# First tiles loaded in pieces, and transposes on TensorE in four-byte words

## What was changed

Tiles 0 to 4 of x are loaded in four pieces of 1024 columns with a semaphore each, and their statistics wait piece by piece. The normalisation of every tile is done in two halves. The transposes read the bf16 tile as f32 words of two numbers, with an f32 identity (`id32`, loaded by SyncE's queue): 16 transposes per tile in place of 32, and ScalarE's copy takes the two numbers apart by its access pattern. Since each word holds two neighbouring features, the host packs the rows of all projection weights in that order. `value` waits for each quarter of the tile, and the order of `turn` and `value` for the first tiles is another. The gate is written as interleaved pairs (`yft`), turned by two f32 transposes per unit on TensorE into the upper half of PSUM bank 7, and copied by ScalarE into `yc`; the 64 DMA transposes go. In the last head the gates are projected one step sooner.

```diff
@@ -16,6 +16,7 @@
 NH = 16
 NKV = 4
 NT = 16
+NPT = 5
 RSC = 0.08838834764831843
 GUARD = (1.02 * RSC) ** 2
...
@@ -63,7 +64,7 @@
             spread(list(range(f0, f0 + n)), list(range(base, base + 64)))
         else:
             for b in range(4):
-                spread([f0 + b], list(range(base + (0, 10, 24, 38)[b], base + (10, 24, 38, 52)[b])))
+                spread([f0 + b], list(range(base + (0, 9, 23, 37)[b], base + (9, 23, 37, 51)[b])))
         f0 += n
     return steps, done
...
@@ -169,13 +170,14 @@
         qch = [b16(25088 + 1024 * i, 512) for i in range(5)]
         qraw, qsw = b16(30208, 512), b16(31232, 512)
         exps = [b16(32256 + 1024 * i, 512) for i in range(4)]
-        ych = [b16(36352 + 1024 * i, 512) for i in range(4)]
+        yft = [b16(36352 + 1024 * i, 512) for i in range(3)]
+        yc = b16(39424, 512)
         turned, wide, wideT = b16(44544, 512), f32(45568, 32), f32(45696, 32)
         ubuf, tbuf, prod = f32(40448, 512), f32(42496, 512), f32(44544, 512)
         xo = [f32(46592, 512), f32(48640, 512)]
-        yfeat = b16(50688, 512)
         hwT = b16(51712, 2048)
         kt = [b16(55808, 2048), b16(59904, 2048)]
+        yps = bank[7][:, 256:512]
         wv4 = b16(0, 16384).rearrange("p (k fc c) -> p k fc c", k=4, c=128)
         xs = [b16(32768, 4096), b16(40960, 4096), b16(51712, 4096)]
...
@@ -184,6 +186,7 @@
         bst = f32(60416, 48)
         mv = f32(60608, 2)
         sdv, rsd, nmr = f32(60616, 1), f32(60620, 1), f32(60624, 1)
+        id32, m32f = f32(51200, 128), f32(61952, 128)
         htok = b16(59904, 2048)
         zl, rv, mf = f32(41984, 128), f32(42496, 128), f32(43008, 128)
...
@@ -218,15 +222,18 @@
         @block.gpsimd
         def _(e):
             def x_load(t):
-                e.dma_start(out=xs[t % 3], in_=xb[128 * t:128 * t + 128, :]).then_inc(s_x[t % 3], 16)
+                if t < NPT:
+                    for q in range(4):
+                        e.dma_start(out=xs[t % 3][:, 1024 * q:1024 * q + 1024],
+                                    in_=xb[128 * t:128 * t + 128, 1024 * q:1024 * q + 1024]).then_inc(s_xp[t][q], 16)
+                else:
+                    e.dma_start(out=xs[t % 3], in_=xb[128 * t:128 * t + 128, :]).then_inc(s_x[t % 3], 16)
             def wv_load(k):
                 e.dma_start(out=wv4[:, k, :, :].rearrange("p fc c -> p (fc c)"),
                             in_=wvp[:, 4096 * k:4096 * k + 4096]).then_inc(s_wv[k], 16)
             x_load(0)
-            e.dma_start(out=c_id[:], in_=i128).then_inc(s_id, 16)
-            e.dma_start(out=c_m32[:], in_=m32).then_inc(s_m32, 16)
             x_load(1)
             wv_load(0)
             x_load(2)
...
@@ -262,6 +269,10 @@
         @block.sync
         def _(e):
+            e.dma_start(out=id32, in_=i128).then_inc(s_id, 16)
+
+            e.wait_ge(s_tr, 12)
+            e.dma_start(out=m32f, in_=m32).then_inc(s_m32, 16)
             e.dma_start(out=c_bq[:], in_=bq2).then_inc(s_cst, 16)
             e.dma_start(out=c_bk[:], in_=bk2).then_inc(s_cst, 16)
             e.dma_start(out=c_bb[:], in_=bb2).then_inc(s_cst, 16)
...
@@ -273,14 +284,6 @@
                 e.dma_start(out=xo[u], in_=xr[u]).then_inc(s_xl[u], 16)
             for st in range(LAST):
                 n = st - PRO
-                for g in GATE_Y.get(st, ()):
-
-                    e.wait_ge(s_y, g + 1)
-                    if g >= 1:
-                        e.wait_ge(s_yt, 16 * g)
-                    if g >= 4:
-                        e.wait_ge(s_avf, g - 3)
-                    e.dma_start_transpose(out=ych[g % 4].rearrange("p (t c) -> p t c", c=128), in_=yfeat).then_inc(s_yt, 16)
                 if n % 16 == 1 and 1 < n <= 64 * NH + 1:
                     u = n // 16 - 1
                     e.wait_ge(s_res, u + 1)
...
@@ -304,10 +307,15 @@
                 e.tensor_tensor(vt4[:, t, :, 0:128], bank[4 + t % 4][:].rearrange("p (k c) -> p k c", c=128),
                                 bvrow.rearrange("p (k c) -> p k c", c=128), ALU.add).then_inc(s_vadd, 1)
+            e.wait_ge(s_id, 16)
+            e.tensor_copy(c_id[:], id32).then_inc(s_idc, 1)
             for t in range(NT):
                 x = xs[t % 3]
-                e.wait_ge(s_x[t % 3], 16 * (t // 3 + 1))
+                if t >= NPT:
+                    e.wait_ge(s_x[t % 3], 16 * (t // 3 - (NPT - 1 - t % 3) // 3))
                 for i in range(8):
+                    if t < NPT and i % 2 == 0:
+                        e.wait_ge(s_xp[t][i // 2], 16)
                     e.bn_stats(bst[:, 6 * i:6 * i + 6], x[:, 512 * i:512 * i + 512])
                 e.drain()
                 e.bn_aggr(mv, bst).then_inc(s_var, 1)
...
@@ -316,8 +324,11 @@
                 e.drain()
                 e.tensor_scalar(nmr, mv[:, 0:1], rsd, -1.0, ALU.mult, ALU.mult)
                 e.drain()
-                e.tensor_scalar(x, x, rsd, nmr, ALU.mult, ALU.add).then_inc(s_xn, 1)
+                e.tensor_scalar(x[:, :2048], x[:, :2048], rsd, nmr, ALU.mult, ALU.add).then_inc(s_xn, 1)
+                e.tensor_scalar(x[:, 2048:], x[:, 2048:], rsd, nmr, ALU.mult, ALU.add).then_inc(s_xn, 1)
                 if t == 4:
+                    e.wait_ge(s_m32, 16)
+                    e.tensor_copy(c_m32[:], m32f).then_inc(s_mc, 1)
                     vadd(0)
                 if t == 5:
                     vadd(1)
...
@@ -366,9 +377,8 @@
                 e.tensor_tensor(h3, h3, rv.unsqueeze(2).to_broadcast([128, 128, 16]), ALU.mult).then_inc(s_hw, 1)
             def finish(u):
-                h, b = u // 4, u % 4
                 e.wait_ge(s_av, 16 * (u + 1))
-                e.wait_ge(s_yt, 16 * (GATE_OF[(h, b)] + 1))
+                e.wait_ge(s_yc, u + 1)
                 e.wait_ge(s_xl[u % 2], 16 * (u // 2 + 1))
                 for k in range(2):
                     zc = bank[3 + k][:].rearrange("p (i c) -> p i c", c=256)[:, :, 128]
...
@@ -379,7 +389,7 @@
                 for i in range(4):
                     mm = e.scalar_tensor_tensor(out=prod[:, 128 * i:128 * i + 128],
                                                 in0=bank[3 + i // 2][:, 256 * (i % 2):256 * (i % 2) + 128],
-                                                scalar=rz[:, i:i + 1], in1=ych[b][:, 128 * i:128 * i + 128],
+                                                scalar=rz[:, i:i + 1], in1=yc[:, 128 * i:128 * i + 128],
                                                 op0=ALU.mult, op1=ALU.mult)
                 mm.then_inc(s_avf, 1)
                 e.drain()
...
@@ -459,9 +469,12 @@
             def gate_y(g):
                 e.wait_ge(s_t, g + 1)
-                if g >= 1:
-                    e.wait_ge(s_yt, 16 * g)
-                e.scalar_tensor_tensor(out=yfeat, in0=tbuf, scalar=1.0, in1=ubuf,
+                if g >= 3:
+                    e.wait_ge(s_yt, g - 2)
+
+                half = lambda a: a.rearrange("p (two c) -> p two c", two=2)
+                e.scalar_tensor_tensor(out=yft[g % 3].rearrange("p (c two) -> p two c", two=2),
+                                       in0=half(tbuf), scalar=1.0, in1=half(ubuf),
                                        op0=ALU.add, op1=ALU.mult).then_inc(s_y, 1)
             for st in range(LAST):
...
@@ -496,8 +509,8 @@
                 tb, c0 = t // 4, 128 * (t % 4)
                 for i in range(4):
                     e.wait_ge(s_tr, t * 4 + i + 1)
-                    e.copy(xn4[:, tb, 8 * i:8 * i + 8, c0:c0 + 128],
-                           bank[i][:].bitcast(BF16).rearrange("p (fc c) -> p fc c", c=128)).then_inc(s_tev, 1)
+                    e.copy(xn4[:, tb, 8 * i:8 * i + 8, c0:c0 + 128].rearrange("p (g two) c -> p g two c", two=2),
+                           bank[i][:].bitcast(BF16).rearrange("p (g c two) -> p g two c", g=4, two=2)).then_inc(s_tev, 1)
             for st in range(LAST):
                 n = st - PRO
...
@@ -510,6 +523,13 @@
                         e.wait_ge(s_av, n - 3)
                     e.activation(exps[n % 4], bank[n % 3][:], AF.Exp, bias=cneg[:, u % 8:u % 8 + 1],
                                  scale=RSC).then_inc(s_exp, 1)
+                if n % 16 == 15 and 0 <= n < 64 * NH:
+                    u = n // 16
+                    e.wait_ge(s_yt, u + 1)
+                    if u >= 1:
+                        e.wait_ge(s_avf, u)
+                    e.copy(yc.rearrange("p (two g c) -> p two g c", two=2, g=2),
+                           yps.bitcast(BF16).rearrange("p (g c two) -> p two g c", g=2, two=2)).then_inc(s_yc, 1)
                 for r in ROPE_EV.get(st, ()):
                     f = ROPES[r]
                     kind, h, b = FILLS[f]
...
@@ -544,22 +564,25 @@
             def turn(t):
                 if t == 0:
                     e.wait_ge(s_id, 16)
-                e.wait_ge(s_xn, t + 1)
                 for i in range(4):
+                    if i % 2 == 0:
+                        e.wait_ge(s_xn, 2 * t + i // 2 + 1)
                     if t >= 1:
```

(54 more changed lines are left out.)

## What the kernel has to compute

```python
# x: (4, 2048, 4096); 32 query heads, 8 key/value heads, head size 128
xn = _layernorm(x, axis=-1)
# attention
xq = (xn @ wq + bq).reshape(B, S, H, D)
xk = (xn @ wk + bk).reshape(B, S, KV, D)
xv = (xn @ wv + bv).reshape(B, S, KV, D)
q, k, v = _rope(xq, cos, sin), _rope(xk, cos, sin), xv   # k, v repeated 4 times over heads
probs = softmax(einsum('bqhd,bkhd->bhqk', q, k) / sqrt(D))
s = einsum('bhqk,bkhd->bqhd', probs, v).reshape(B, S, E)
# gate
base_out = einsum('bsd,od->bso', xn, W_base) + b_base
weights = sparsemax(einsum('bsd,ed->bse', xn, W_router) + b_router)
h = einsum('bsd,edr->bser', xn, lora_A)
g = silu(base_out + einsum('bser,bse,ero->bso', h, weights, lora_B))
return x + s * g
```

## Where the time went without the edit

| | us |
|---|---|
| three timed runs | 1695.13, 1851.94 (median), 1957.29 |
| profiled execution, own time | 1694.6 |
| its span, slowest of 8 cores (1690.3 to 1692.7) | 1692.7 |
| TensorE matmul busy | 1647.1 (97%) |
| TensorE weight load busy (overlaps) | 924.9 (55%) |
| VectorE busy | 689.8 (41%) |
| ScalarE busy | 892.6 (53%) |
| GpSimd busy | 87.1 (5%) |
| chain that ended last: TensorE, DMA, VectorE | 92%, 4%, 2% |

### Profiler output for the unedited kernel

How to read it: one execution, slowest core, us unless ns; L and a number is a source line. 1 busy time by engine, 2 the same in 40 slices (tenths; PEclk the granted TensorE clock), 3 DMA queues, 4 the chain that set the end, 5 groups by cost and what they waited for, 6 DMA issues and landing times.

```text
span 1692.7 us, 35001 instructions; the slowest of 8 cores (1690.3 to 1692.7 us)
## 1 busy us (share of the span) xinstructions
PE 1647.1 (97%) x11808; PEld 924.9 (55%) x11808; DVE 689.8 (41%) x1836; ACT 892.6 (53%) x1333; POOL 87.1 (5%) x193
## 2 busy tenths in 40 slices
PE   2899999999999999999999999999999999999998
PEld 2755754555555555555555555555555555555555
DVE  4688265242443333333524242424424242424242
ACT  2344014554556565644556565544556565656566
POOL 1000000000000000000000000000000000000000
PEclk9999999999999999999999999999999999999999
DMA  9965612222222222222222323232232222232311
GB/s 149 159 107 94 110 25 38 61 55 51 48 58 58 58 58 58 58 51 52 56 58 48 69 47 65 52 80 46 49 61 55 61 55 61 55 61 55 61 33 45
DMA packets 62923, 106.62 MB, mean 63 GB/s; under 512 B 38688, under 2 KB 38688, under 8 KB 55456
## 3 DMA queue, kind: packets, MB, share of 16 engines
q0 software_dynamic: 8784, 62.13, 22.4%
q1 hardware_dynamic: 53968, 42.24, 9.1%
HBM read 141.32 MB, written 16.78 MB: 93 GB/s over the span
## 4 chain that ended last, share of the span: by engine, by line
PE 92%; DMA 4%; DVE 2%; issue 1%; DVEq 0%; POOL 0%; ACT 0%; ACTq 0%; POOLq 0%
PE pb L626 31%; PE pb L622 27%; PE pb L638 14%; PE pb L654 13%; PE pb L563 5%; DMA ar<-wvp 2%; PE pb L601 2%; DMA ar<-xb 2%; PE pb L554 1%; DVE ar L311 0%; DVE ar L422 0%; DVE part L425 0%; DVE ar L366 0%; DVE ar L399 0%; ACT ar L511 0%
## 5 line engine op out<-in xcount | busy, mean ns | idle before, releaser
L511 ACT ACTIVATE ar<-pb,cneg 128x512 bf16<-128x512 f32 x1024 | 701.4, 687 | 585.3 <-PE pb L654 578.7
L626 PE MATMUL pb<-xnt,ar 128*128 128x512 bf16 x2560 | 636.8, 379 | 0.0
L622 PE MATMUL pb<-xnt,ar 128*128 128x512 bf16 x2048 | 527.3, 379 | 0.0
L638 PEld LDWEIGHTS pb<-vt,ar 128*128 128x128 bf16 x4096 | 301.1, 98 | 202.3 <-issue 1.3
L654 PE MATMUL pb<-ar 128*128 128x512 bf16 x1024 | 388.0, 379 | 0.5 <-ACT ar L511 0.5
L626 PEld LDWEIGHTS pb<-xnt,ar 128*128 128x128 bf16 x2560 | 249.9, 98 | 248.4
L638 PE MATMUL pb<-vt,ar 128*128 128x129 bf16 x4096 | 378.5, 220 | 0.4 <-ACT ar L511 0.4
L622 PEld LDWEIGHTS pb<-xnt,ar 128*128 128x128 bf16 x2048 | 200.4, 98 | 191.7
L563 PE MATMUL pb<-ar,xnt 128*128 128x128 bf16 (+1 forms) x896 | 118.9, 295 | 12.8 <-DMA ar<-wvp 8.7
L422 DVE STREAM_TRANSPOSE ar<-ar 128x512 bf16<-128x512 bf16 x80 | 56.9, 711 | 156.7 <-ACT ar L533 156.2
L375 DVE RECIPROCAL rz<-pb 128x2 f32<-128x2 f32 x128 | 15.2, 160 | 255.8 <-PE pb L638 255.8
(11 more groups left out here) (68 smaller groups left out, 671.2 us busy)
## 6 DMA issues: line engine op xcount, KB each, us to landing
ar<-wblk POOLq DMA_DIRECT2D x36, 1056.0 KB, 10.6
ar<-xb POOLq DMA_DIRECT2D x16, 1024.0 KB, 11.0
ar<-xr SPq DMA_DIRECT2D x64, 256.0 KB, 2.7
out<-ar SPq DMA_DIRECT2D x64, 256.0 KB, 2.0
ar<-wvp POOLq DMA_DIRECT2D x4, 1024.0 KB, 29.7
ar<-law POOLq DMA_DIRECT2D x1, 1088.0 KB, 9.8
ar<-ar SPq DMA_TRANSPOSE x64, 2.7
ar<-cosf POOLq DMA_DIRECT2D x1, 512.0 KB, 15.9
```

What stands on the lines that cost most here:

```text
L511: e.activation(exps[n % 4], bank[n % 3][:], AF.Exp, bias=cneg[:, u % 8:u % 8 + 1], scale=RSC).then_inc(s_exp, 1)
L622: mm = e.matmul(ps[:], wt[:, 128 * j:128 * j + 128], xn4[:, b, j, :] if j < 32 else hwT[:, 512 * b:512 * b + 512], start=j == 0, stop=j == 32)
L626: mm = e.matmul(ps[:], wt[:, 128 * j:128 * j + 128], xn4[:, b, j, :], start=j == 0, stop=j == 31)
L638: mm = e.matmul(bank[3 + k // 2][:, 256 * (k % 2):256 * (k % 2) + 129], exps[m % 4][:, 128 * k:128 * k + 128], vt4[:, i, u // 16, 0:129], ...
```

## A guess before measuring

It took VectorE, then TensorE, to bound the first stage from tile 5, and a full TensorE from 120 us on. 1694.6 - 1 - 5 + 12 gave near 1700; it predicted 1699 us, range 1686 to 1722.

## Measured

The edit cost 1.4% of the run time.

The change made the kernel slower: 1720.16 us (median of 13 runs) against 1695.53 (median of 13), a ratio of 1.014 with a 95% interval of 1.0117 to 1.0163, 24.6 us between the medians. On the chips of the experiments some cores of most runs, of the kernel before as well, were granted a lower TensorE clock in the first stage and took about 25 us longer there, so the experiments are read from cores with a granted clock above 0.99, and from the head stage (from the first score to the end), which took the same time on such cores too.

The account below looks back on a forecast made before the run.

Parts of the forecast that it names:

- its term for the gate: Head stage: 128 transposes on TensorE at 0.09 us replace 64 free DMA transposes, 12 us more; ScalarE has room for the copies.
- the strongest way to slower: Four passes per word transpose, 0.24 us each: 31 us for the gate, 21 us more in the first stage, 1745 us.
- the price of a transpose: Four-byte word transpose on TensorE: taken as 0.09 us; 0.06 by columns, 0.12 by bytes, 0.24 with four passes.
- The start: First stage, up to tile 5's turn: halved normalisation starts it about 0.7 us sooner, smaller requests aside; 1 us off.
- the turns of x: First stage: 16 word transposes per tile, 1.44 us against 1.95 for 32; 0.5 saved on each of 11 tiles, 5 us off.

## Review

### Why the prediction was wrong in size

**What it got right.** The prediction was 1699 us, some 4 more than before; the change cost 24.6. It saw that TensorE is full through the head stage (from the first score to the end), so that each instruction added there costs its own time, and that the DMA transposes it replaces were free. That gave its term for the gate the right direction. With the gate turned by DMA and all the rest changed, the head stage took 1416.4 us, against 1440.4 with the change and 1416.1 before; with the gate's part alone on the old kernel it took 1440.3. The main cause of the measured 24 us is thus the turn of the gate on TensorE, in two parts: 63 x 0.218 = 13.7 us for the transposes (those of the last unit cost nothing that shows), and 10.1 us for 12 waits of 0.80 to 0.96 us. That 1720 lies inside the stated range of 1686 to 1722 is luck: the strongest way to slower that the prediction named, a transpose of 0.24 us, did not happen, and the wait that did was not in it.

**The term that was missing: the wait.** The prediction priced the gate's turn as "128 x 0.09 = 12 us more", instructions only. The diff also has `e.wait_ge(s_nmax, norms)` ahead of the transposes, which share PSUM bank 7 with a small matmul, that of the norm bound. In 12 of 64 units that matmul stands in the same step, right ahead of them; TensorE then waits for VectorE's maximum of numbers it has just made, with nothing else to do. The prediction passed over this wait and so put it at nothing; it measured 10.1 us. Moving the turn one step earlier, where no such matmul stands, took 9.6 us off the head stage (1440.4 to 1430.8), and TensorE's wait for the maximum vanished from the trace.

**The term that was mis-sized: the price of a transpose.** It took 0.09 us, a guess between 0.06 (as a bf16 one) and 0.12 (by bytes). The trace and a run with each transpose issued twice, which added 13.5 us for 128 more, give 0.109 (0.437 us per unit for four, 0.218 for two). So 13.7 us, not 12. In the first stage the same guess was to save 0.5 us on each of eleven tiles, 5 us in all. There too the f32 transposes start 0.109 us apart, and the bf16 ones started 0.056 apart: the 0.061 that the prediction read divides a busy time that counts the last transpose to its end. So 16 take 1.74 us, from the first to the next matmul, where 32 took 1.79: half the instructions at twice the price, the price by bytes, and 11 x 0.05 = 0.5 us saved in place of 5. Turns 5 to 15 began 88.1 us apart after the change and 89.6 before, as means of the cores.

The Trainium skill, "TensorE: Matmul & The Clock Gate", section "Weight-path perf modes — Fast Weight Load (FWL) and DoubleRow", says that the fast weight load is on for 128 weights of a type other than FP32. Its section "LDWEIGHTS (loading the stationary operand)" puts a weight load at columns / 1.2 ns, an estimate of 107 ns for 128 columns. The trace agrees in part: the weight loads of these f32 transposes take 140 ns, where those of the bf16 score matmuls take 98, and one transpose per 109 ns, close to the 107, is what a full TensorE gave. No run here separates the load from the bytes streamed. The same page's "Terms" says that the transpose mode is four times faster for FP32. Against what, no run here shows; the measured 0.109 us is less than half of the 0.24 that the prediction named as its worst case, four passes over the data.

**The start.** The prediction took 1 us off, 0.7 of it for the halved normalisation, and said that earlier waits for data can't be won back, since tile 5 is loaded whole behind loads of the same bytes. The halving did its part: from the statistics of tile 5 to its turn 7.3 us pass in place of 7.9. The rest was worse than not won back: tile 0 is turned 4.4 us sooner, tile 1 7.6, but tile 5's statistics begin 2.2 us later than before (76.2 against 74.0 as means of the cores), its turn 1.6, and the first score 0.5. The prediction assumed that requests of the same bytes take the same time. What the DMA queue moved from 5 to 65 us speaks against that; before, and after (queue: packets, MB, share of 16 engines):

```profile
q0 software_dynamic: 1603, 9.68, 99.2%
```

```profile
q0 software_dynamic: 3367, 8.93, 100.6%
```

The engines are busy throughout in both, with 9.68 MB in 16 x 60 x 0.992 us, 10.2 bytes per ns and engine, before, and 8.93 MB, 9.25 bytes per ns, after. In this stretch the 2 KB packets of the pieces moved at 8.7 bytes per ns, and the 8 KB packets of whole tiles and weights at 10.2 before and 10.4 after. The load of tile 5 was requested 5.3 us sooner than before (42.3 us in place of 47.6), took 33.8 us in place of 26.4, and so landed 2.1 us later. With tiles 0 to 4 loaded whole and nothing else different from the changed kernel it took 28.1 us and landed at 70.1 us instead of 76.1: the pieces, and for at most 1.8 us by estimate the value bias that then landed later, put off the data that set the pace. What this costs the first score is not settled: in that run the late bias held VectorE until 82 to 85 us, and with the bias requested first as well the first score came at 272.9 us (mean of four cores) in place of 275.6, a gain smaller than the spread of the cores, 6 us.

**The sum.** The prediction added 1694.6 - 1 - 5 + 12: the start, the turns of x, the turn of the gate. The traces give +0.5 for the whole first stage in place of -6, +13.7 for the gate's transposes in place of +12, +10.1 for the waits in place of nothing, and 0.5 elsewhere in the steps: 24.8, with the medians 24.6 apart.

### What to carry to other kernels

Work that is moved to the engine that is full costs its whole time, even if what it replaces looked slow: a transpose by DMA of 2.7 us off the critical path was free, 0.22 us on TensorE was not. For each new instruction on the full engine, list its waits and ask in which places the producer stands right ahead of it; a shared buffer or PSUM bank makes such pairs, and shifting one of the two by a step can remove them (here 9.6 us). Data that arrive sooner for the first tiles gain nothing where a later load sets the pace, and loading them in pieces can slow that load (33.8 us here, 28.1 with whole loads). A small load requested late can stand behind the large ones (256 KB took 40.3 us to land here).

### What was not expected of the hardware

- A 128x128 transpose of f32 words on TensorE took 0.109 us from start to start at full clock, between bf16 matmuls and in the turns of x alike, a bf16 one 0.056: packing two numbers in a word halved the instructions and not the time.
- The cost of the gate's turn in step 15 was 23.45 to 23.84 us on every core of the four kernels that have it there, whatever their first stage did.
- A load of 256 KB of bias, broadcast over the partitions, needed 40.3 us to land when requested at 44.5 us behind whole loads of x and weights, 24.3 on the same core number behind loads in pieces, and 13.0 in the kernel before, requested at 3 us.
- A load of 1 MB of x took 33.8 us to land behind loads in pieces of 256 KB (2 KB packets), and 28.1 behind whole ones (8 KB packets), as means of eight cores.
- With TensorE busy throughout, one core was granted 0.81 of the clock from 100 to 220 us, neither the full nor the half of it, and had its first score at 303.8 us where a core at full clock in the same run had 274.9. The head stage of both took 1416.4 to 1416.5 us.
